# Two of four taps of a short convolution: TensorE or VectorE

### What is the reference?

```python
def _L0_attn_b_ref(x, W_in, b_in, conv_w, conv_b, W_x, b_x, W_dt, b_dt, A_log, D, W_out, b_out):
    xz = x @ W_in + b_in                                   # 256 -> 2 x 512 channels
    xh, z = jnp.split(xz, 2, axis=-1)
    xc = jnp.transpose(xh, (0, 2, 1))
    xc = jax.lax.conv_general_dilated(xc, conv_w, window_strides=(1,), padding=[(d_conv - 1, 0)],
             dimension_numbers=('NCH', 'OIH', 'NCH'), feature_group_count=d_inner)   # 4 taps
    xc = xc + conv_b[None, :, None]
    xh = jax.nn.silu(jnp.transpose(xc, (0, 2, 1)))
    A = -jnp.exp(A_log)
    Bmat = (xh @ W_x + b_x)[..., d_state:]                 # 16 states
    delta = jax.nn.softplus(xh @ W_dt + b_dt)
    # h = exp(d_t * A) * h + d_t * b_t * u_t, for 512 channels x 16 states; ys: h summed over states
    y = (jnp.swapaxes(ys, 0, 1) + xh * D) * jax.nn.silu(z)
    return y @ W_out + b_out
```

### What does the change do?

Matmuls keep the first two taps. VectorE multiplies the last tap by its weight and adds the bank out of PSUM, writing `xh` in SBUF, and then adds the third tap in SBUF. The bias goes into the silu, which is now one instruction for each block, and the matmuls of the first step size wait block by block. The slots of all five tables, the banks' assignment and the waits for them are laid anew.

```diff
-PE_AT = dict(turn0=-28, in_=(-26, -25, -25, -24, -23, -23, -23, -22), conv=(-21, -21, -19, -17), step=(-14, -11, -7, -2), b=-9,
-             z=(10, 19, 28, 36), out=(38, 38, 38, 41), turn1=46, gate=(49, 50, 55, 55, 56, 56), ...
+PE_AT = dict(turn0=-27, in_=(-26, -25, -25, -24, -23, -23, -23, -22), conv=(-21, -20, -18, -18), step=(-14, -11, -7, -3), b=-9,
+             z=(10, 20, 28, 36), out=(38, 38, 38, 40), turn1=47, gate=(50, 50, 55, 55, 55, 56), ...
-ACT_AT = dict(... put_in=(-22, -22, -22, -22, -21, -21, -19, -19), put_conv=(-16, -16, -15, -12), silu=-12, ...
+ACT_AT = dict(... put_in=(-23, -22, -21, -21, -20, -19, -18, -18), silu=-12, ...
-DVE_AT = dict(moment0=-29, shift0=-22, pads=-26, delta=(-6, -3, 1, 8), ... moment1=43, ... split=(-26, 51))
+DVE_AT = dict(moment0=-29, pads=-19, delta=(-6, -3, 0, 9), ... moment1=45, ... split=(-26, 50),
+              conv=(-18, -17, -17, -14))
...
-            conv_bank = (0, 1, 2, 2)
+            conv_bank = (0, 1, 2, 0)
...
-                    for j in range(TAPS):
-                        mm = nc.tensor.matmul(ps[conv_bank[k]][:], tap_diag[:, k, j, :], xh_pad[:, k, j:j + L], start=(j == 0), stop=(j == TAPS - 1))
+                    for j in range(TAPS - 2):
+                        mm = nc.tensor.matmul(ps[conv_bank[k]][:], tap_diag[:, k, j, :], xh_pad[:, k, j:j + L], start=(j == 0), stop=(j == TAPS - 3))
                     mm.then_inc(conv_done, 1)
...
                     for k in range(KI):
+                        if m == 0:
+                            pe.wait_ge(xh_ready, b * KI + k + 1)
                         mm = nc.tensor.matmul(ps[step_bank[m]][:], w_dt[:, k, m * P:(m + 1) * P], xh[p][:, k, :],
...
-                def put_conv(b, p, m):
-                    act.wait_ge(conv_done, b * KI + m + 1)
-                    nc.scalar.activation(xh[p][:, m, :], ps[conv_bank[m]][:], ACT.Identity, bias=conv_b[:, m:m + 1]).then_inc(conv_put, 1)
-
                 def silu_in(b, p):
                     nc.scalar.preload_act_table_set("silu_and_others")
-                    act.wait_ge(conv_put, b * KI + KI)
-                    nc.scalar.activation(xh[p][:], xh[p][:], ACT.Silu).then_inc(xh_ready, 1)
+                    for m in range(KI):
+                        act.wait_ge(conv_put, b * KI + m + 1)
+                        nc.scalar.activation(xh[p][:, m, :], xh[p][:, m, :], ACT.Silu, bias=conv_b[:, m:m + 1]).then_inc(xh_ready, 1)
...
+                def last_taps(b, p, m):
+                    dve.wait_ge(conv_done, b * KI + m + 1)
+                    nc.vector.scalar_tensor_tensor(xh[p][:, m, :], xh_pad[:, m, TAPS - 1:], conv_w[:, m, TAPS - 1:TAPS], ps[conv_bank[m]][:],
+                                                   ALU.mult, ALU.add).then_inc(conv_last, 1)
+                    dve.wait_ge(conv_last, b * KI + m + 1)
+                    nc.vector.scalar_tensor_tensor(xh[p][:, m, :], xh_pad[:, m, TAPS - 2:TAPS - 2 + L], conv_w[:, m, TAPS - 2:TAPS - 1],
+                                                   xh[p][:, m, :], ALU.mult, ALU.add).then_inc(conv_put, 1)
```

More of the change, by code:

```diff
@@ L65 @@
 FRONT_PE = dict(turn0=18, in_=(19, 27, 35, 38, 38, 43, 43, 43), conv=(43, 48, 49, 53), step=(56, 79, 82, 88), b=79)
-FRONT_ACT = dict(apply0=14, turned0=14, put_in=(22, 27, 35, 36, 37, 41, 44, 44), put_conv=(44, 44, 44, 47), silu=55, pre=(57, 74, 79),
-                 b=78, exp=(57, 78, 79), onep=(64, 78, 80), log=(78, 79, 80))
+FRONT_ACT = dict(apply0=14, turned0=14, put_in=(22, 27, 35, 36, 37, 41, 44, 44), silu=55, pre=(57, 74, 79), b=78, exp=(57, 78, 79),
+                 onep=(64, 78, 80), log=(78, 79, 80))
@@ L68 @@
 FRONT_POOL = dict(scale0=47, fix=(71, 72), du=(76, 76))
-FRONT_DVE = dict(moment0=1, shift0=1, pads=18, split0=11, lost=(75, 76, 78), delta=(78, 82))
-PE_AT = dict(turn0=-28, in_=(-26, -25, -25, -24, -23, -23, -23, -22), conv=(-21, -21, -19, -17), step=(-14, -11, -7, -2), b=-9,
[L71 to L75, removed]
@@ L76 @@
-POOL_AT = dict(scale0=-27, fix=(-6, -3, 1, 7), du=(-1, -1, 12, 20), scale1=46, gate_y=(15, 25, 32, 39))
-DVE_AT = dict(moment0=-29, shift0=-22, pads=-26, delta=(-6, -3, 1, 8), skip=(13, 21, 30, 38), residual=(39, 39, 40, 43), moment1=43,
-              shift1=45, hidden=(61, 62, 62, 62, 63, 63), residual4=(66, 66, 68, 69), lost=(-9, -5, -2, 3), split=(-26, 51))
+FRONT_DVE = dict(moment0=1, pads=18, split0=11, lost=(75, 76, 78), delta=(78, 82), conv=(44, 44, 44, 47))
+PE_AT = dict(turn0=-27, in_=(-26, -25, -25, -24, -23, -23, -23, -22), conv=(-21, -20, -18, -18), step=(-14, -11, -7, -3), b=-9,
+             z=(10, 20, 28, 36), out=(38, 38, 38, 40), turn1=47, gate=(50, 50, 55, 55, 55, 56), up=(57, 59, 59, 60, 62, 62),
+             down=(63, 63, 65, 65))
@@ new lines @@
+ACT_AT = dict(apply0=-26, turned0=-25, put_in=(-23, -22, -21, -21, -20, -19, -18, -18), silu=-12, pre=(-9, -8, -2, 1), b=-5,
+              exp=(-9, -5, -2, 3), log=(-7, -4, -1, 6), copy=(9, 19, 27, 35), apply1=49, turned1=51, gate=(53, 53, 58, 58, 60, 60),
+              silu_g=61, onep=(-9, -5, -1, 4))
+POOL_AT = dict(scale0=-27, fix=(-6, -3, 0, 9), du=(-2, -2, 13, 21), scale1=47, gate_y=(17, 27, 32, 39))
+DVE_AT = dict(moment0=-29, pads=-19, delta=(-6, -3, 0, 9), skip=(13, 21, 30, 38), residual=(39, 39, 40, 43), moment1=45,
+              hidden=(61, 62, 62, 62, 64, 64), residual4=(66, 66, 69, 69), lost=(-9, -5, -2, 3), split=(-26, 50),
+              conv=(-18, -17, -17, -14))
@@ L284, in build @@
             in_done, in_put, z_ready = sem("in_done"), sem("in_put"), sem("z_ready")
-            conv_done, conv_put, xh_ready = sem("conv_done"), sem("conv_put"), sem("xh_ready")
+            conv_done, conv_last, conv_put, xh_ready = sem("conv_done"), sem("conv_last"), sem("conv_put"), sem("xh_ready")
             dt_done, pre_put, abs_put, exp_done, onep_done, log_done = (sem("dt_done"), sem("pre_put"), sem("abs_put"),
@@ L332, in build @@
             down_bank = (1, 2, 0, 1)
-            out_bank = (2, 0, 1, 0)
-            in_bank = (2, 0, 1, 2, 1, 2, 0, 2)
-            conv_bank = (0, 1, 2, 2)
-            gate_bank = (0, 1, 2, 0, 2, 0)
-            step_bank = (2, 1, 2, 0)
-            up_bank = (1, 0, 1, 2, 1, 2)
+            out_bank = (2, 0, 1, 2)
+            in_bank = (2, 0, 1, 0, 1, 2, 0, 2)
+            conv_bank = (0, 1, 2, 0)
+            gate_bank = (0, 1, 2, 0, 1, 0)
+            step_bank = (2, 1, 2, 1)
+            up_bank = (1, 0, 1, 2, 2, 0)
             z_bank = (1, 0, 0, 2)
-            turn_bank = ((0, 1), (0, 1))
-            b_bank = 1
+            turn_bank = ((0, 1), (1, 2))
+            b_bank = 2
             def pipeline_a(eng, part_a, setup_a, front):
@@ L379, in second_stage_prepared @@
                 eng.wait_ge(b_out_loaded, 16)
-                eng.wait_ge(s_taps, KI * TAPS)
+                eng.wait_ge(s_taps, KI * (TAPS - 2))
                 eng.wait_ge(w_in_low, 1)
@@ L801, in turn_y @@
                         if at(b, 0):
-                            pe.wait_ge(conv_put, 5)
+                            pe.wait_ge(conv_put, 8)
                         else:
@@ L826, in turn @@
                                 elif at(b, 1):
-                                    pe.wait_ge(abs_put, 4)
+                                    pe.wait_ge(conv_put, 4)
                                 elif at(b, 2):
-                                    pe.wait_ge(abs_put, 8)
+                                    pe.wait_ge(y_skipped, 3)
                                 else:
@@ L835, in turn @@
                                 elif at(b, 1):
-                                    pe.wait_ge(bt_put, 1)
+                                    pe.wait_ge(abs_put, 4)
                                 elif at(b, 2):
-                                    pe.wait_ge(bt_put, 2)
+                                    pe.wait_ge(abs_put, 8)
                                 else:
@@ L842, in turn @@
                             if k == 0:
[L843 to L849, removed]
                                 if at(b, 14):
@@ L855, in turn @@
                                     pe.wait_ge(conv_put, (b + 2) * KI + 2)
+                            elif k == 1:
+                                if at(b, 14):
+                                    pe.wait_ge(x3_ready, 60)
+                                elif at(b, 15):
+                                    pe.wait_ge(x3_ready, 64)
+                                else:
+                                    pe.wait_ge(conv_put, (b + 2) * KI + 3)
                         for t in range(TT):
@@ L884, in input_proj @@
                     elif m == 3:
-                        pe.wait_ge(in_put, b * 2 * KI + 1)
+                        pe.wait_ge(in_put, b * 2 * KI + 2)
                     elif m == 4:
@@ L888, in input_proj @@
                     elif m == 5:
-                        pe.wait_ge(in_put, b * 2 * KI + 4)
-                    elif m == 6:
                         if at(b, 0):
-                            pe.wait_ge(in_put, 2)
```

(91 more changed lines are left out.)

### What did one profiled run look like?

One profiled execution on the slowest core, in us unless ns is written; L12 is line 12 of the kernel. 1 busy time (PEld: TensorE's weight loads), 2 busy tenths in 40 slices (PEclk: granted clock), 3 DMA queues, 4 the chain that ended last, 5 costly groups with the idle time before them and its releaser, 6 DMA issues.

```text
span 2886.9 us, 38421 instructions
## 1 busy us (share of the span) xinstructions
PE 2693.2 (93%) x13060; PEld 2058.8 (71%) x13060; DVE 2332.0 (81%) x2579; ACT 1531.5 (53%) x2392; POOL 1867.2 (65%) x1048
## 2 busy tenths in 40 slices
PE   6798999899989778899999999999999999999978
PEld 5677777777777645676776776767767767767756
DVE  6888888888888448888888888888888988888882
ACT  3112211221122257678677677687686786776851
POOL 3333333333333149888888888887888888888880
PEclk8899999999999889999999999999999999999989
DMA  4000000000000011021020210210210210201100
GB/s 130 8 15 30 15 15 15 29 15 15 15 29 8 30 74 66 1 82 49 34 75 15 74 67 15 82 67 15 81 67 16 81 66 16 82 29 53 67 8 15
DMA packets 58240, 120.12 MB, mean 42 GB/s; under 512 B 8018, under 2 KB 35668, under 8 KB 58068
## 3 DMA queue, kind: packets, MB, share of 16 engines
q1 hardware_dynamic: 57268, 116.85, 11.3%
q10 hardware_dynamic: 800, 1.08, 0.1%
HBM read 100.62 MB, written 17.30 MB: 41 GB/s over the span
## 4 chain that ended last, share of the span: by engine, by line
PE 57%; issue 22%; DVE 9%; POOL 8%; ACT 3%; DMA 0%; DVEq 0%; POOLq 0%; ACTq 0%; SPq 0%
PE py L789 12%; PE pm L926 8%; PE pm L905 6%; PE pm L954 6%; DVE state L1687 5%; PE pm L1051 4%; POOL prod L1412 4%; PE pm L1021 4%; PE pm L991 4%; PE pm L1073 3%; PE pm L961 2%; POOL x_res L1421 1%; POOL drive L1453 1%; PE pc L679 1%; PE pf L750 1%
## 5 line engine op out<-in xcount | busy, mean ns | idle before, releaser
L1453 POOL TENSOR_TENSOR drive<-b_all,du 128x1024 f32<-128x1024 f32 x512 | 1233.6, 2429 | 150.2 <-DVE state L1687 148.0
L1687 DVE TENSOR_TENSOR_SCAN state<-pd,drive 128x1024 f32<-128x1024 f32 x512 | 1154.6, 2279 | 207.9 <-ACT pd L1248 138.8
L1248 ACT ACTIVATE pd<-delta,a_neg 128x511 f32<-128x511 f32 x1024 | 661.6, 684 | 139.4 <-DVE state L1687 137.1
L789 PEld LDWEIGHTS py<-ident,state 128*128 128x128 f32 x4096 | 475.0, 143 | 155.6 <-issue 79.7
L789 PE MATMUL py<-ident,state 128*128 128x128 f32 x4096 | 528.2, 278 | 51.8 <-DVE state L1687 41.9
L1412 POOL TENSOR_TENSOR prod<-prod 128x512 f32<-128x512 f32 x128 | 236.1, 1869 | 458.9 <-DVE prod L1606 458.9
L1207 ACT COPY quarters_in<-pc 128x512 f32<-128x512 f32 x64 | 37.5, 586 | 411.3 <-PE pc L658 411.3
L954 PE MATMUL pm<-xh,w_dt 128*128 128x512 f32 x512 | 231.6, 596 | 1.8 <-ACT xh L1277 1.8
L926 PE MATMUL pm<-m_hidden,tap_diag 128*128 128x512 f32 x512 | 227.6, 592 | 0.0
L1216 ACT ACTIVATE gated<-pf 128x512 f32<-128x512 f32 x96 | 57.5, 599 | 225.0 <-PE pf L707 164.0
L1606 DVE TENSOR_TENSOR prod<-quarters_in,spec 128x1024 f32<-128x1024 f32 x128 | 176.6, 1421 | 0.0
(11 more groups left out here) (165 smaller groups left out, 4820.4 us busy)
## 6 DMA issues: line engine op xcount, KB each, us to landing
b_all<-b_mid SPq DMA_DIRECT2D x128, 512.0 KB, 7.3
x_in<-in_L_attn_a_x SPq DMA_DIRECT2D x16, 512.0 KB, 4.0
x_mid<-x_res SPq DMA_DIRECT2D x16, 512.0 KB, 2.8
m_norm<-x_mid SPq DMA_DIRECT2D x16, 512.0 KB, 3.9
x_back<-x_mid SPq DMA_DIRECT2D x16, 512.0 KB, 3.8
out_x<-x_back SPq DMA_DIRECT2D x16, 512.0 KB, 2.9
tap_diag<-in_L_attn_a_filter_time ACTq DMA_DIRECT2D x1, 1024.0 KB, 6.6
hidden<-in_L_attn_b_W_in SPq DMA_DIRECT2D x1, 1024.0 KB, 4.9
```

The costliest lines, as they stand in the source:

```text
L789: mm = nc.tensor.matmul(ps_y[:, t * P:(t + 1) * P], state[u % STATES][:, j, t * P:(t + 1) * P], ident[:], start=(g == 0 and j == 0 and t = ...
L1248: e = nc.scalar.activation(decay[u % 2][:, j, 1:], delta[:, k, 1:], ACT.Exp, scale=a_neg[:, k, n:n + 1])
L1453: nc.gpsimd.tensor_tensor(drive[u % DRIVES][:], b_all[:, g * GN:(g + 1) * GN, :], du[:, k, :].unsqueeze(1).to_broadcast([P, GN, L]), ALU.m ...
L1687: nc.vector.tensor_tensor_scan(state[u % STATES][:].rearrange("p g n -> p (g n)"), decay[u % 2][:].rearrange("p g n -> p (g n)"), drive[u ...
```

### What were the times without the change?

| | |
|---|---|
| time, median of 3 runs | 2888.37 us (2887.46 to 2888.58) |
| profiled execution: own time, span | 2888.66 us, 2886.9 us |
| TensorE matmuls busy in the span | 2693.2 us (93%) |
| VectorE | 2332.0 us (81%) |
| GpSimd | 1867.2 us (65%) |
| ScalarE | 1531.5 us (53%) |
| scans on VectorE (line 1687) | 512 of 2279 ns |
| drives on GpSimd (line 1453) | 512 of 2429 ns |

### What did the forecast say?

TensorE was taken to set the pace, with VectorE almost level after the change (104 against 100 to 103 us). A period near 107.4 us, 3.7 less over 16 sequences, took 60 us off: 2828 us, range 2792 to 2868.

### What happened to the run time?

Change in run time: +2.5%.

The changed kernel takes 2959.58 us (median of 4 runs, 2954.08 to 2966.92) against 2888.47 for the kernel before: 1.0248 times as long, 95% interval 1.0226 to 1.0271. It is 71 us slower, where 60 us less were forecast. The profiled execution took 2954.08 us itself, with a span of 2952.2 us.

What follows compares the result with a forecast made beforehand.

Steps and rivals of the forecast that it cites:

- What bounds the kernel: Second stage: TensorE sets the pace, its matmuls busy 109.85 and 110.46 us in two 111.1 us stretches, one sequence each.
- the relief: Convolution on TensorE: two of four taps leave each of four blocks, about 6.9 us less per sequence, floor 104.2 us.
- The cost of the taps: VectorE's eight new operations: 0.73 us out of PSUM, 0.75 to 1.43 in SBUF, adding 5.9 to 8.6 us per sequence.
- how much waiting would remain: VectorE's scans waited 9.2 us per sequence for ScalarE's decays; part should shrink, the part behind silu and table loads stays.
- case on the other side: SBUF taps cost 1.43 us, all 9.2 us of waiting remain: VectorE needs 112.2 us, kernel about 2906 us; slower 0.11.

### Why the prediction failed

- **What bounds the kernel, and the relief.** The prediction said that TensorE sets the pace, with 110 of 111 us busy per sequence, and that half of the convolution's matmuls, 6.9 us, come off. The matmuls did go. But TensorE's busy time fell only from 110.3 to 106.7 us per sequence, at a mean granted clock of 0.96 instead of 1.00, and its idle time grew from 0.9 to 10.0, which is more than the relief. The period went from 111.2 to 116.7. The engine that had been the limit ended up waiting, by way of ScalarE, for the one that took over its work.

- **The cost of the taps.** The tap out of PSUM was put at 0.73 us and took 0.73. For the one in SBUF the prediction gave 0.75 to 1.43, from two operations of the same form; it took 1.79 of mean. The mis-sized term is this one: the taps were to add 5.9 to 8.6 us to VectorE's 94 and added 4 x (0.73 + 1.79) = 10.1, and VectorE came to 104.3 us per sequence where 100 to 103 was the forecast. The number 1.43 in the trace of before was itself no price but a mean over operations that took between 0.8 and 2.4 us, and each began while GpSimd worked. In the trace after, the tap ends about 0.55 us behind a GpSimd instruction (1669.13 against 1668.58) when it begins while GpSimd works, and takes 0.75 when GpSimd is idle. The Trainium skill states a rule for such a pair (DVE is VectorE): "A DVE instruction with two SBUF inputs contends with a GpSimd instruction that reads SBUF" (SBUF — State Buffer, Who interferes with whom). The taps agree with it: 2.10 us where GpSimd was at work, 0.75 where it was not. The scan, which has two SBUF inputs too, does not: it took 2.28 us beside a working GpSimd and 2.28 beside an idle one. Sending the first sum through PSUM, so that neither tap has two SBUF inputs, brought the tap to 0.75 us under the same GpSimd work and the kernel from 2960 to 2928 us.

- **The step that failed most: how much waiting would remain.** From 100 to 103 us of VectorE's work and 104.2 of TensorE's the prediction made a period of 107.4. That leaves about 5 us of idle time on VectorE and 3.2 on TensorE, and it gave no sum for either. Measured were 12.4 (16.7 before) and 10.0. Of VectorE's idle time the prediction counted only the 9.2 us in which scans waited for ScalarE's decays, and expected a part of them to go. Scans did wait less, 6.7 us per sequence in all against 13.5 before. The longest wait in the sequence looked at fell from 5.00 to 2.60 us; it stands where ScalarE does its silus and their table loads. But other waits of VectorE grew from 3.2 to 5.7, and TensorE, which had hardly waited, now waited 6.6 us per sequence for one copy on ScalarE that was held up by late scans. The prediction has no term for that. Its case on the other side (103 us of work and 9.2 of waits, 2906 us) had the engine and the direction right, but 104.3 and 12.4 are the measured 116.7, and it was 54 us short.

- **Main cause.** The kernel is 71 us slower because TensorE stands still for 10.0 us of each sequence where it stood for 0.9, and it does so because scans come late. VectorE, which works its list in order and owes everyone the scans, got 9.8 us longer per sequence, with three of the four blocks of taps in a burst ahead of scans 16 to 18. ScalarE's decays, GpSimd's drives and the sums on TensorE all wait for these scans. In the sequence looked at the burst held one scan in 10.3 us, TensorE then stood still for 6.63 us, and its granted clock fell to 1.2 GHz within that wait. At the slots of the change and with two matmuls for each block, the runs show it by taking load off VectorE: with the copy that TensorE waited for moved two slots ahead, VectorE was busy for 104.4 us per sequence and the kernel took 2948 us; with both taps through PSUM as well, 100.7 and 2901; with one tap left out besides, 97.2 and 2878. The mean granted clock was 0.96, 0.99 and 0.99 in these, and TensorE busy for 108.8, 106.0 and 105.4 us, so a part of the gain came as faster matmuls. Both taps through PSUM alone gave back 32 us, moving the copy alone 12, both 59 of the 71.

- **The slots laid anew** aren't needed for a loss, but they have a share in this one that no run separates. The same taps at the old slots took 2996 us, 108 more than before and 36 more than the change. Four matmuls with ScalarE emptying the bank took 2950 at the new slots, 62 more than before, though VectorE had no part of the convolution; measured from there the taps cost 10 us.

- **What stays open.** Even with the copy moved, no tap with two SBUF inputs and one tap left out, TensorE idled 6.0 us and VectorE 14.2 per sequence: the period was 111.4, not the 105.4 of TensorE's own work. These are waits from engine to engine at these slots, and no run looked for a layout without them. So whether two taps on VectorE can pay at all here isn't shown. How the 12 us that remained above the kernel before, with the copy moved and both taps through PSUM, divide between VectorE's work and the layout wasn't tried either.

### What carries over to other kernels?

Before work goes to an engine that is 85% busy, ask which of its idle time is waste and which is kept by its order: here 12.4 of 16.7 us stayed. Price an operation by its form and by who else is at work: look at the spread behind a mean (0.8 to 2.4 us behind 1.43), and give an elementwise operation one input in PSUM where GpSimd is busy beside it. And move work out of the engine that sets the pace only if the new piece does not stand, in order, ahead of what that same engine waits for.

### What did the runs show of the hardware that was not expected?

The scan has two SBUF inputs as well, but it isn't held up: between 1200 and 2700 us of the kernel after, 249 scans beside which GpSimd worked for nearly all their time took 2.28 us of mean, and the 26 beside which it was idle 2.28. The tap, with half the elements, went from 0.75 to 2.10.

TensorE's clock followed the stall. Windows of the kernel after around the wait of 6.63 us:

```profile
1655.00:1676.00 21.00, 18.96 (x98) 13.25 (x97) 19.88 (x23) 11.62 (x20) 15.21 (x9) 1.00 0.00 1
1676.00:1683.00 7.00, 0.48 (x4) 0.24 (x3) 7.00 (x5) 4.12 (x8) 4.95 (x3) 0.77 0.00 0
1683.00:1690.00 7.00, 6.89 (x35) 6.48 (x36) 6.92 (x5) 6.95 (x9) 5.86 (x3) 0.74 0.01 2
1690.00:1700.00 10.00, 10.00 (x46) 6.19 (x45) 6.24 (x4) 9.36 (x15) 5.85 (x4) 1.00 0.00 0
```

TensorE worked for 0.48 us of the 7 in the second line. The granted clock is at its lower level, 1.2 GHz, for a part of both stretches of 7 us (their means are 0.77 and 0.74), and then back at 2.4. The sums that follow the wait (24 records, L790) take 4.54 us, where 16 took 1.91 at the full clock. Over 1300 to 2700 us the mean is 0.96 against 1.00 before; with the copy moved two slots ahead and both taps through PSUM it was 0.99. So a part of the time that the stall cost was paid in slower matmuls behind it; how much of the 71 us that is, no run separates. It isn't needed for a loss: four matmuls at the new slots kept 1.00 and still lost 62 us.
